# Self loops and the first float32r part on GpSimd, the first widening ahead of the layer norm

**Trace summary.** One profiled execution on the slowest core, in us unless ns is written; L12 is line 12 of the kernel. 1 busy time (PEld: TensorE's weight loads), 2 busy tenths in 40 slices (PEclk: granted clock), 3 DMA queues, 4 the chain that ended last, 5 costly groups with the idle time before them and its releaser, 6 DMA issues.

```text
span 888.5 us, 9830 instructions
## 1 busy us (share of the span) xinstructions
PE 831.5 (94%) x3966; PEld 495.8 (56%) x3966; DVE 598.8 (67%) x941; ACT 515.7 (58%) x402; POOL 35.2 (4%) x40
## 2 busy tenths in 40 slices
PE   7899977999997999999989999989999999989995
PEld 3232212322244433332468876768888888878884
DVE  3889877976745766757994325676688687854233
ACT  4999999999954899998647521011011101135530
POOL 0000000011200000000030000000000000000000
PEclk9899999999996999999999999999999999999999
DMA  6777755443332287866000000000000000000001
GB/s 228 276 285 283 288 225 183 174 166 143 134 154 92 108 296 285 289 249 240 1 1 1 0 1 1 1 0 1 1 1 0 1 1 1 1 0 1 24 24 47
DMA packets 17803, 93.42 MB, mean 105 GB/s; under 512 B 1888, under 2 KB 7008, under 8 KB 7136
## 3 DMA queue, kind: packets, MB, share of 16 engines
q1 hardware_dynamic: 17216, 92.68, 27.7%
q10 hardware_dynamic: 544, 0.13, 0.1%
HBM read 57.16 MB, written 35.65 MB: 104 GB/s over the span
## 4 chain that ended last, share of the span: by engine, by line
issue 51%; ACT 23%; PE 19%; DVE 5%; POOL 1%; DMA 0%; POOLq 0%; ACTq 0%; DVEq 0%
PE ps L1116 7%; ACT big L385 5%; PE ps L1121 4%; ACT big L392 3%; ACT x_now L407 3%; ACT x_now L413 3%; ACT x_now L385 2%; PE ps L1014 2%; PE ps L1095 2%; ACT f_all L407 1%; ACT big L407 1%; ACT big L413 1%; ACT f_all L413 1%; ACT x_now L392 1%; PE ps L1032 1%
## 5 line engine op out<-in xcount | busy, mean ns | idle before, releaser
L543 ACT ACTIVATE f_all<-f_all 128x1024 f32<-128x1024 f32 x32 | 33.8, 1057 | 209.3 <-DVE f_all L954 207.5
L1376 PE MATMUL ps<-node_a,f_all 128*128 128x257 f32 x512 | 115.3, 383 | 2.5 <-ACT f_all L543 2.5
L601 DVE TENSOR_TENSOR big<-big,adj_t 128x1024 f32<-128x1024 f32 x88 | 101.8, 1217 | 22.0 <-ACT big L392 22.0
L1349 PE MATMUL ps<-big 128*128 128x256 f32 x512 | 111.8, 379 | 0.0
L1376 PEld LDWEIGHTS ps<-node_a,f_all 128*128 128x128 f32 x512 | 97.4, 192 | 17.0 <-issue 2.7
L1349 PEld LDWEIGHTS ps<-big 128*128 128x128 f32 x512 | 96.7, 190 | 12.9
L1116 PE MATMUL ps<-big,node_b 128*64 128x512 f32 x352 | 88.3, 623 | 16.0 <-DVE big L601 16.0
L503 ACT ACTIVATE wide<-adj_t 128x1024 fp32r<-128x1024 bf16 x64 | 65.7, 1071 | 44.1 <-PE ps L1275 35.4
L385 ACT ACTIVATE big<-f_all,f_half 128x2048 f32<-128x2048 f32 x44 | 85.5, 1988 | 2.0 <-DVE f_all L749 1.9
L1156 PE MATMUL ps<-big,node_b 128*64 128x512 f32 x256 | 85.4, 595 | 0.8 <-DVE big L637 0.8
L392 ACT ACTIVATE big<-big 128x2048 f32<-128x2048 f32 x44 | 81.3, 1894 | 0.0
(11 more groups left out here) (198 smaller groups left out, 1176.5 us busy)
## 6 DMA issues: line engine op xcount, KB each, us to landing
big<-odd_heads SPq DMA_DIRECT2D x24, 1024.0 KB, 4.9
odd_heads<-big SPq DMA_DIRECT2D x22, 1024.0 KB, 3.9
node_a<-in_adjT SPq DMA_DIRECT2D x16, 1024.0 KB, 5.3
odd_heads<-x_now SPq DMA_DIRECT2D x10, 1024.0 KB, 4.5
f_all<-odd_heads SPq DMA_DIRECT2D x8, 1024.0 KB, 4.8
x_now<-in_x SPq DMA_DIRECT2D x1, 2048.0 KB, 9.6
out<-x_now SPq DMA_DIRECT2D x4, 512.0 KB, 2.9
w_all<-in_weights SPq DMA_DIRECT2D x1, 1792.0 KB, 9.3
```

Source lines behind the costliest of these rows:

```text
L601: v.tensor_tensor(tile[:, o:o + N // 2], tile[:, o:o + N // 2], adj_t[:, t % NB, o:o + N // 2], ALU.mult).then_inc(mask_done, 1)
L1349: mm = pe.matmul(ps[:, k % 4, b * ICH:(b + 1) * ICH], feat_1[:, f, (2 * k + b) * P:(2 * k + b + 1) * P], feat_2[:, f, n * ICH:(n + 1) * IC ...
L1376: mm = pe.matmul(ps[:, 4 + b, 0:F + 1], prob_t[:, n % 2, j, b * P:(b + 1) * P], vals[:, j, :], start=j == 0, stop=j == NB - 1)
```

**Old kernel.**

| | us |
|---|---|
| time, median of 3 runs | 891.14 (890.76 to 891.22) |
| time of the profiled execution | 890.35 |
| its span | 888.5 |
| TensorE matmul busy | 831.5 |
| VectorE busy | 598.8 |
| ACT busy | 515.7 |
| GpSimd busy | 35.2 |

**Computes.**

```python
def _L1_gnn_ref(H_in, A, W):
    A_ = A + jnp.eye(A.shape[0], dtype=A.dtype)
    d_inv_sqrt = jax.lax.rsqrt(A_.sum(axis=1))
    A_norm = A_ * d_inv_sqrt[:, None] * d_inv_sqrt[None, :]
    H_out = jnp.matmul(jnp.matmul(A_norm, H_in), W)
    return jax.nn.relu(H_out)
...
x = _layernorm(x + _L0_gnn_ref(x, adj, adj, ...), axis=-1)
x = _layernorm(x + _L1_gnn_ref(x, adj, L1_gnn_W), axis=-1)
```

**Modification.** GpSimd now adds the self loops, as soon as the last mask of the first layer is formed, and forms the high part of each group behind the group's layer norm; VectorE keeps the low part and the later removal of the self loops. ACT widens all eight pairs of the first chunk before it applies the layer norm, instead of two pairs behind each group.

```diff
--- before.py
+++ after.py
@@ -341,11 +341,24 @@
 
             for g, l in ((g, l) for g in range(NG) for l in range(2)):
                 power(dinv[:, l, g, :], deg_ve[:, l, g, :], GB)
+            def high_part(g):
+
+                pool.wait_ge(ln_done, g + 1)
+                pool.tensor_tensor(high[0][:, GB * g:GB * g + GB, :], x_now[:, GB * g:GB * g + GB, :],
+                                   dinv[:, 0, g, :].unsqueeze(2).broadcast_to([P, GB, F]), ALU.mult).then_inc(high_ready, 1)
+
             power(bn_rs[:], bn_ve[:], FB)
             power(bn_rs[:], bn_ve[:], FB)
+            pool.wait_ge(mask_done, MASKS + 2 * STEPS)
+            for blocks in diagonal:
+                pool.tensor_tensor(blocks, blocks, eye_b[:].unsqueeze(1).broadcast_to([P, blocks.shape[1], P]), ALU.add)\
+                    .then_inc(loops_set, 1)
             power(bn_rs[:], bn_ve[:], FB)
-            for g in range(NG):
+            ln_power(0, 0, 0)
+            for g in range(1, NG):
                 ln_power(0, g, g % 2)
+                high_part(g - 1)
+            high_part(NG - 1)
             with pool.Fori(0, NG) as g:
                 ln_power(1, g, 0)
 
@@ -504,6 +517,8 @@
                                ACT.Copy).then_inc(wide_ready, 1)
 
             act.wait_ge(loops_set, 2)
+            for p in range(WIDE):
+                widen(0, p)
             for t in range(NG):
                 act.wait_ge(ln_shift_ready, t + 1)
                 for b in range(GB):
@@ -511,8 +526,6 @@
                     ins = act.activation(x_now[:, GB * t + b, :], ps[:, 2 * t + b // 2, o:o + F], ACT.Identity,
                                          scale=ln_rs[:, t % 2, b:b + 1], bias=ln_shift[:, t % 2, b:b + 1])
                 ins.then_inc(ln_done, 1)
-                for p in range(2 * t, 2 * t + 2):
-                    widen(0, p)
 
             def drain_ax(layer):
 
@@ -670,10 +683,9 @@
                                                  par[:, shift, c:c + 1], ALU.mult, ALU.subtract)
                 return ins
 
-            def batchnorm(buf, gain, shift, ins, meanwhile):
+            def batchnorm(buf, gain, shift, ins):
 
                 power = bn_variance(ins)
-                meanwhile()
                 step(bn_affine(power, gain, shift, bn_a, bn_b))
                 for o in (0, N // 2):
                     for c in range(FB):
@@ -726,10 +738,10 @@
                     v.wait_ge(elu_done, 8 + elu_n)
                     return bn_measure(dst, 7)
 
-            def self_loops(op):
+            def drop_self_loops():
 
                 for blocks in diagonal:
-                    v.tensor_tensor(blocks, blocks, eye_b[:].unsqueeze(1).broadcast_to([P, blocks.shape[1], P]), op)\
+                    v.tensor_tensor(blocks, blocks, eye_b[:].unsqueeze(1).broadcast_to([P, blocks.shape[1], P]), ALU.subtract)\
                         .then_inc(loops_set, 1)
 
             def take_degrees(chunk, row):
@@ -813,7 +825,7 @@
             take_pair(1)
             elu_join("yw", yT, None, heads_first=True, chunks=range(NC, 2 * NC))
             last = elu_join("dec", feat_1, yT, measure=True)
-            batchnorm(feat_1, G_DEC, B_DEC, last, meanwhile=lambda: self_loops(ALU.add))
+            batchnorm(feat_1, G_DEC, B_DEC, last)
 
             def ln_measure(ln, g, slot):
 
@@ -834,12 +846,13 @@
 
             def split(layer, ln, g):
 
-                v.wait_ge(ln_done, g + (NG * ln + 1))
-                hi = high[layer][:, bass.ds(GB * g, GB), :]
-                v.tensor_tensor(hi, x_now[:, bass.ds(GB * g, GB), :],
-                                dinv[:, layer, bass.ds(g, 1), :].rearrange("p a b -> p (a b)").unsqueeze(2).broadcast_to([P, GB, F]),
-                                ALU.mult).then_inc(high_ready, 1)
-                if layer == 0:
+                if layer:
+                    v.wait_ge(ln_done, g + (NG * ln + 1))
+                    hi = high[layer][:, bass.ds(GB * g, GB), :]
+                    v.tensor_tensor(hi, x_now[:, bass.ds(GB * g, GB), :],
+                                    dinv[:, layer, bass.ds(g, 1), :].rearrange("p a b -> p (a b)").unsqueeze(2).broadcast_to([P, GB, F]),
+                                    ALU.mult).then_inc(high_ready, 1)
+                else:
                     v.wait_ge(full["l0"], 8 if g % 2 else 4)
                 v.wait_ge(high_ready, g + (NG * layer + 1))
                 for t in range(GB):
@@ -904,7 +917,7 @@
                     ln_apply(ln, g, 0)
 
             gcn_tail(0, 1)
-            self_loops(ALU.subtract)
+            drop_self_loops()
 
 
             for k in range(8):
```

**Predicted.** TensorE was taken as the bound from 461.06 us on; loops gone (-0.85), GpSimd beginning sooner (-0.4) and the dearer high part (+1.1) gave some 0.15 us earlier, eaten by the low clock: 891.0 us, range 889.4 to 892.6.

**Outcome.** Slower: a run takes 0.88% more time than it did.

The kernel became slower: 902.13 us (898.38 to 902.22) against 891.18 us (890.76 to 893.14) in the first comparison. These two medians of four runs each lie 11 us apart, a ratio of 1.0123; the ratio on record is 1.0088 with the interval 1.0063 to 1.0112, which leaves those 11 us outside. Repeated later, with ten runs of the changed kernel, it was 901.48 against 893.76 us, 7.7 us more, ratio 1.0080 (1.0054 to 1.0106). Both ratios say 7 to 8 us.

What follows compares the result with a forecast made beforehand.

Steps and rivals of the forecast that it cites:

- work that leaves: Hand-over after the last batch norm: without VectorE's self loops (1.29 us) GpSimd's power gets cheaper, everything starts 0.85 us earlier.
- The high part: the price: First float32r part, moved from VectorE (1.22 us) to GpSimd: estimated 2.35 us, 1.1 more, beginning about 0.4 us sooner.
- ACT's widening leaves the chain: Layer norm before the convolution: second group ready about a microsecond earlier, which TensorE at half clock would hardly use.
- The low clock remains: First convolution's start: gaps before 461.06 remain, so TensorE's half clock from 462 to 464 remains and eats the 0.15 us.
- The strongest way to slower: GpSimd needs 4 us per product, low parts come 1.6 us or more later, 893.0 us; slower by over 0.2%: 0.16.

**Why the prediction was wrong.**

The forecast was no change, 891.0 us in a range of 889.4 to 892.6; the kernel came out about 7.7 us slower in the larger comparison (901.48 against 893.76 us), and 11 us by the medians of the first four runs of each. The main cause is that VectorE steps on the path stood still for as long as a GpSimd operation ran beside them: one step took 4.19 us instead of 0.69. The edited stage, from an ELU join near the end of the first layer to the convolution's first product with its weights, took 71.36 us instead of 64.36. Of these 7.0 us the loops on GpSimd make 4.0 to 4.6 and the high parts 2.4 to 3.0. With the high parts alone put back on VectorE the stage took 68.99 us; with the loops alone put back, 67.36; with both put back, 64.36.

- **The loops were taken as work that leaves.** This step failed. The forecast priced what VectorE no longer does (1.29 us, and 0.85 off the batch norm's power, which GpSimd took beside it) and gave no price to the same work on GpSimd, as if an idle engine cost nothing. There it took 5.0 us instead of 1.29. The gain was real: the power fell from 1.54 to 0.71 us, and with the loops on GpSimd and the high parts on VectorE the stretch from the batch norm's variance to the convolution's first product with its weights was 1.1 us shorter than before. But the operation of 1920 columns took GpSimd 4.2 us, and for that long it held a VectorE step that takes 0.69 us. The step lies on the path: TensorE stood 5.96 us in front of the next products instead of 2.23, and after that wait its granted clock averaged 0.57 for 6.8 us, where it had been at full speed before. Together this made 5.6 us up to the batch norm's variance: 3.7 in the steps and 1.9 behind them. Cut into sixteen operations, the same addition cost 2.2 us there, 1.1 in the steps and 1.1 behind them. A VectorE step waits for the operation that runs when it comes.

- **The forecast saw the collision from one side only.** It read that the power on GpSimd is slower beside VectorE's additions, and did not ask what GpSimd would do to VectorE. The Trainium skill, "SBUF — State Buffer", section "SBUF: two separate sides", says that a pair of ports is shared as an exclusive lock between GpSimd and those VectorE operations that use both of their port pairs or, against a GpSimd operation that reads SBUF, have two inputs there: whichever starts first has it for the whole instruction, and the other blocks. The trace agrees: the step, with two inputs from SBUF, began 0.56 us behind a GpSimd operation of 4.20 us, took 4.19 us, and ended 0.55 us behind it.

- **The high part: the price was near, the bill incomplete.** The high part moved to GpSimd too, at an estimated 2.35 us per product, scaled from a pass with one input. That was too high; it took 1.89, against 1.22 on VectorE, and it began 10.72 us after the variance, against 11.20 with the product alone put back on VectorE: 0.48 us earlier, where 0.4 was said. With the power's 0.83 us this brought the start of the first low part 0.66 us forward (0.15 was forecast). But the second group's product began while that low part ran, and the low part took 3.31 us instead of 1.67; the forecast had no term for this. So the 78 products started 1.0 us later after the variance (16.1 us against 15.1), and TensorE worked at half clock behind that start for 4.3 us instead of 3.4. The Trainium skill, "GPSIMD Engine Reference", section "Engine selection", calls GpSimd about twice as slow for two inputs. Here it was 1.5 times for the high part (1.89 against 1.22 us) and 3.9 times for the loops (5.04 against 1.29).

- **"ACT's widening leaves the chain" and would bring nothing: right, for another reason.** The forecast had the second group ready about a microsecond earlier and TensorE, at half clock, unable to use it. With the early widening alone the stage took 64.36 us, as before, and the kernel 894.12 against 893.64 us. ACT did deliver the second group 1.8 us earlier, but VectorE came to it at the same time as before, 17.0 us after the variance. With the high parts on GpSimd the early group was taken 13.7 us after the variance, and this is the product that met the first low part. That the widening opened the way to this collision is likely, but no run shows it.

- **"The low clock remains": right, but too small.** It was taken as a fixed loss. In these runs it was longer behind longer waits: at the products behind the ELU join none behind a wait of 2.23 us (before), 3.4 us behind 3.35 (the loops in sixteen pieces) and 6.8 us behind 5.96 (the changed kernel).

- **The strongest way to slower named GpSimd's own slowness** (4 us for each product, 893.0 us). The way was another one: the products took 1.9 to 2.1 us, and VectorE paid.

The edited stage does not explain all of the 11 us of the first comparison. In the changed kernel's profile the ELU join began 6.0 us later than before, ahead of every edited instruction; 3.2 us of that was there at the first product on x, and most of the rest came around 260 us, where TensorE's granted clock averaged 0.87 instead of 1.00. With the early widening alone the profile was 4.9 us late there, and yet that kernel was no slower than the kernel before. Twelve products instead of six on zeros at the entry brought that product from 11.88 to 10.52 us and the kernel to 899.39 us. In the repeat the difference was 7.7 us. What of the entry is the program's and what is chance was not settled.

**What to carry to other kernels.**

Moving a pass from VectorE to an idle GpSimd is not free where VectorE is on the path: look at which VectorE steps will run during it, those with two inputs from SBUF first, and price each at the length of the whole GpSimd operation that it may meet, plus what TensorE's wait does to the clock. If the work has to sit there, cut it into short operations (16 pieces brought the held step from 4.19 to under 1 us), or put it into a stretch where VectorE idles. Read a slowdown between two engines from both sides: a row that shows A slower beside B says that B may be slower beside A.

**What the runs showed of the hardware that was not expected.**

- A VectorE operation on four elements per partition took 1.52 us instead of 0.17 beside a GpSimd product, while the batch norm aggregations right before it, at the start of the same product, kept their 0.28 us for three.
- Pieces of 128 columns took GpSimd 0.8 to 0.9 us each next to VectorE steps with two inputs from SBUF, and 0.4 us next to VectorE additions with one input from PSUM, which lost nothing either. In all they took 9.7 us, against 5.0 for the two long operations.
- The entry decides about microseconds: where the last of the first weights landed 4.4 instead of 3.5 us after issue, the first weight products took 2.07 instead of 1.16 us, and the first product on x came 3.16 us later.
